# Beginning a local layer's MLP ahead of row 3's layer norm, with the GELU table loaded earlier and row 3's root set between two GELUs

**Profile.** How to read it: one execution, slowest core, us unless ns; L and a number is a source line. 1 busy time by engine, 2 the same in 40 slices (tenths; PEclk the granted TensorE clock), 3 DMA queues, 4 the chain that set the end, 5 groups by cost and what they waited for, 6 DMA issues and landing times.

```text
span 1353.6 us, 30609 instructions
## 1 busy us (share of the span) xinstructions
PE 1155.9 (85%) x11572; PEld 710.7 (53%) x11572; DVE 863.2 (64%) x2306; ACT 887.3 (66%) x2382; POOL 664.8 (49%) x678
## 2 busy tenths in 40 slices
PE   7973177858999999999879899997899879899978
PEld 5431167824555555555434666663566633566643
DVE  4468811357777777777463899894667734666743
ACT  4672011227887888888667788884888852789962
POOL 1021065527676776776240222223988820888820
PEclk8996568979999999999999899998999999999999
DMA  9002124430000000000030222220011100011100
GB/s 335 10 0 62 60 83 161 157 103 0 2 1 1 1 1 1 1 1 1 1 144 1 72 73 73 72 61 33 23 30 29 30 8 0 22 30 25 28 15 31
DMA packets 30336, 60.38 MB, mean 45 GB/s; under 512 B 5443, under 2 KB 17227, under 8 KB 29550
## 3 DMA queue, kind: packets, MB, share of 16 engines
q1 hardware_dynamic: 28142, 56.68, 13.5%
q0 software_dynamic: 2048, 1.74, 0.5%
HBM read 45.36 MB, written 6.55 MB: 38 GB/s over the span
## 4 chain that ended last, share of the span: by engine, by line
PE 61%; ACT 16%; DVE 12%; issue 6%; POOL 2%; another core or an unknown queue 1%; DMA 1%; SPq 0%; ACTq 0%; DVEq 0%; POOLq 0%
ACT win_soft_local L1686 7%; PE bank L1234 5%; PE pair L1180 4%; PE bank L1221 4%; PE bank L1654 4%; PE bank L1635 4%; PE bank L1191 3%; PE bank L2454 3%; PE pair L1645 2%; PE bank L2153 2%; ACT win_sq_local L2235 2%; PE pair L1183 2%; PE bank L1674 2%; PE bank L1666 2%; PE pair L1191 2%
## 5 line engine op out<-in xcount | busy, mean ns | idle before, releaser
L1462 POOL TENSOR_TENSOR rope_part<-rope_part,rope_tab 128x512 f32<-128x512 f32 x64 | 81.5, 1273 | 91.5 <-DVE rope_part L1376 91.5
L2375 POOL TENSOR_TENSOR win_part<-win_part,scaled_tab 128x512 f32<-128x512 f32 x64 | 92.0, 1437 | 64.5 <-DVE win_part L2312 64.3
L1720 POOL TENSOR_TENSOR win_soft_alibi<-win_soft_alibi,win_inv_alibi 128x384 f32<-128x384 f32 x64 | 52.8, 826 | 138.7 <-DVE win_inv_alibi L1709 138.7
L1686 ACT ACTIVATE win_soft_local<-bank,win_neg_max_local,rq 128x128 f32<-128x128 f32 x256 | 114.1, 475 | 0.0
L1221 PEld LDWEIGHTS bank<-ident,soft 128*128 128x128 f32 x640 | 69.6, 140 | 80.0 <-ACT softT L1319 44.0
L1303 ACT ACTIVATE soft<-bank,neg_max 128x256 f32<-128x256 f32 (+3 forms) x224 | 110.9, 511 | 1.0 <-DVE neg_max L1382 0.9
L1221 PE MATMUL bank<-ident,soft 128*128 128x128 f32 x640 | 102.0, 282 | 7.4 <-ACT softT L1319 3.7
L1474 POOL TENSOR_SCALAR soft<-soft,exp_inv 128x128 f32<-128x128 f32 (+1 forms) x128 | 95.4, 762 | 11.0 <-DVE exp_inv L1406 11.0
L278 POOL TENSOR_SCALAR h<-ln_norm,mod 128x512 f32<-128x512 f32 x28 | 24.2, 867 | 153.7 <-DVE ln_norm L262 153.7
L1382 DVE CUSTOM_DVE_ANT_0 bank<-bank,att_mask 128x128 f32<-128x128 f32 (+3 forms) x224 | 98.3, 498 | 0.0
L1319 ACT ACTIVATE softT<-bank 128x512 f32<-128x512 f32 x128 | 77.7, 607 | 9.0 <-PE bank L1221 6.7
(11 more groups left out here) (406 smaller groups left out, 3290.1 us busy)
## 6 DMA issues: line engine op xcount, KB each, us to landing
sloped<-in_alibi_bias SPq DMA_DIRECT2D x22, 384.0 KB, 3.3
moe_w<-in_moe_w SPq DMA_DIRECT2D x8, 960.0 KB
y_tok<-in_moe_w SPq DMA_DIRECT2D x8, 960.0 KB
v_even<-v_odd SPq DMA_DIRECT2D x32, 128.0 KB, 2.2
moe_w<-in_alibi_bias SPq DMA_DIRECT2D x10, 384.0 KB, 3.3
v_even<-v_odd SPq DMA_DIRECT2D x32, 96.0 KB, 2.2
y_dram<-zeros SPq DMA_DIRECT2D x8, 256.0 KB
htok_dram<-htok SPq DMA_DIRECT2D x2, 1024.0 KB
```

Of the source, the lines that this page charges most:

```text
L1462: nc.gpsimd.tensor_tensor(rope_part[2 * piece + 1][:, :], rope_part[2 * piece + 1][:, :], rope_tab[:, 2 * piece + 1, :], ALU.mult).then_in ...
L1686: nc.scalar.activation(a["soft"][u % 2][:, j, :], tile, ACT.Exp, bias=low, scale=rq[:, u % 2, j:j + 1], accum_out=a["sum"][:, u % 2, j:j + ...
L1720: nc.gpsimd.tensor_tensor(a["soft"][u % 2][:, js, :], a["soft"][u % 2][:, js, :], a["inv"][:, u % 2, js].unsqueeze(2).to_broadcast([128, 4 ...
L2375: nc.gpsimd.tensor_tensor(swapped, swapped, scaled_tab[:, 2 * j + 1, :], ALU.mult) \
```

**Old kernel.**

| what | us |
|---|---|
| median of 3 runs | 1360.74 |
| lowest and highest of the 3 | 1355.19, 1364.13 |
| the profiled execution's own time | 1355.46 |
| its span, first to last instruction | 1353.6 |

**Task.**

```python
x = x + o @ wo                        # local attention, windows of 64
h = shift_token(x)                    # half of the channels one token back
h = (h - h.mean(-1)) / sqrt(h.var(-1) + 1e-05) * ln_g + ln_b
h = h @ w1 + b1                       # 128 -> 2 x 341
a, g = split(h, 2)
h = a * gelu(g)
x = x + h @ w2 + b2                   # 341 -> 128
```

**Change tried.** Three things move, in both layers. On ACT, row 3's square and root leave the end of `local_act`; an explicit load of the Gelu table stands there, right behind row 2's root. The square comes behind the first Gelu, and the root (with a load of the Ln and Exp table ahead of it and a load of the Gelu table behind it) comes behind the fourth Gelu, f = 3. On PE, `down(0)` and `up(2)` now come ahead of row 3's variance. On DVE, row 3's `ln_normed`, and in layer 0 `scale_tables`, move from ahead of the MLP to behind the fifth product (f = 4).

```diff
@@ local_act
             ln_root(act, k, 2)
-            ln_squared(act, k, 3)
-            ln_root(act, k, 3)
+            nc.scalar.preload_act_table(ACT.Gelu)
@@ local_dve
             ln_normed(dve, k, 2)
-            ln_normed(dve, k, 3)
@@ ahead of up_bank
+        ROOT_BEHIND = 3
@@ mlp_pe
             up(0)
             ln_centred(pe, 8 + l, 3)
-            up(1)
-            ln_variance(pe, 8 + l, 3)
-            down(0)
-            for f in range(1, 3 * B):
+            for f in range(3 * B):
                 if f + 1 < 3 * B:
                     up(f + 1)
+                if f == 1:
+                    ln_variance(pe, 8 + l, 3)
                 down(f)
@@ mlp_act, behind the Gelu of step f
+                if f == 12 * l:
+                    ln_squared(act, 8 + l, 3)
+                if f == 12 * l + ROOT_BEHIND:
+                    nc.scalar.preload_act_table_set("natural_log_exp_and_others")
+                    ln_root(act, 8 + l, 3)
+                    nc.scalar.preload_act_table(ACT.Gelu)
@@ mlp_dve, behind the product of step f and a row's update
+                    if f == 12 * l + ROOT_BEHIND + 1:
+                        ln_normed(dve, 8 + l, 3)
+                        if l == 0:
+                            scale_tables(dve, 1)
@@ block of the vector engine
                 local_dve(dve, l)
-                if l == 0:
-                    scale_tables(dve, 1)
```

**Estimate beforehand.** PE was taken as the bound, idle at each local layer's seam and then at low clock. Gains of 4.69 in layer 0 and 4.86 in layer 1, together 9.55, off 1360.74 gave 1351.2; range 1345.5 to 1357.0.

**After the run.** The edit saved 0.65% of the run time.

The changed kernel takes 1351.88 us, the median of 13 runs (1345.12 to 1355.5), the one before 1359.49 in 13 runs (1351.47 to 1366.32). The ratio is 0.9935 with a 95% interval of 0.9915 to 0.9955, which is 8.8 us less (6.1 to 11.6); the two medians lie 7.6 apart. 1351.2 was forecast.

The account below looks back on a forecast made before the run.

Parts of the forecast that it names:

- (a): Layer 0's seam: down(0) comes 6.24 earlier, a net gain of 5.38 after the variance's 0.86.
- (b): Behind the seam's gap: the low clock's cost of 1.79 in each layer is taken as gone.
- (c): Row 3's square behind Gelu 0: 0.6 on ACT, hidden; nothing taken, 0.4 a layer kept.
- (d): Row 3's root and two table loads behind Gelu 3: a new stall of 1.23 at down(4) in each layer.
- (e): DVE behind hidden 4, layer 0: ln_normed and scale_tables, 3.05 together, make a second stall of 1.25 at down(5).
- the fall of the clock at the new stalls: Rival: each fall costs up to 1.79; one to three give 1353.0 to 1356.6; chance 0.20.
- The dearer switch: Rival: a table switch on ACT costs more than its row, 7.7 in all, time 1358.9; chance 0.04.
- The loss in layer 1's attention: Rival: layer 0's gain is lost again in layer 1's attention, time 1355.9; chance 0.05.

Follow-up runs that it names:

- e7: The kernel before, with only layer 1's table multiplications moved singly behind f = 5, 7, 8 and 10 of layer 0; no ratio, intervals 39.72 and 39.64.
- e2: The changed kernel with two more table loads behind row 3's root in both layers; ratio to the kernel before 0.995.
- e6: The changed kernel with row 3's root on DVE, no table load between Gelus, and the tables behind f = 7, 8 and 10; ratio to before 0.9914.
- e4: The changed kernel with scale_tables back ahead of layer 0's MLP; no ratio, intervals 35.26 and 34.17.
- e5: The kernel before, unaltered, timed against itself; ratio 0.9996.
- e3: The changed kernel with layer 1's table multiplications placed singly behind f = 5, 7, 8 and 10 of layer 0; ratio to before 0.9889.
- e10: The same kernel as e3, timed again; ratio to before 0.9906.
- e8: The changed kernel again, unaltered; ratio to before 0.9921.

**Why the prediction was right.**

Taken by its own steps:

(a) The early start held to 0.01: down(0) is 4.39 behind up(0), 4.38 was worked out. The load behind row 2's Exp sets it: Gelu 0 starts 1.29 behind the load, and PE has just issued up(1).

(b) The clock's 1.79 a layer is gone in all four executions of the changed kernel; the granted clock stayed at 1.00 over both new stalls. The size was a size of that one profile: 1.9 and 1.6 in the copy of before, 2.6 in e7. The gain against an average execution of before may therefore be somewhat larger than against that profile.

(c) The square under the Gelu table is free, as taken.

(d) The switch between Gelus delays down(4) by 1125.62 - 1121.81 - 2.577 = 1.23, exactly the term. e2 shows that it grows load by load, and e6 that it is gone with the loads and the root: it is ACT's chain between the two Gelus.

(e) The lump on DVE delays down(5) by 1.16 where 1.25 was worked out. The working said nothing of what e4 shows, that the tables had cost as much in their old place under the new order; the sum is not touched by that.

The sum was 9.55, the seams gave 9.22; the small rest is spread over first passes behind a gap, which take about 0.1 more. That the time came out within 0.7 of the forecast is partly luck: it was counted from 1360.74, the median of 3 runs of before, which is 1359.49 in 13.

Of the rivals, the fall of the clock at the new stalls did not come, at 1.07 of idleness, in any of the runs; e2 shows that the place could have lost it, with 3.65 of idleness, in one layer out of two and for 1.66 of PE's time. The dearer switch is refuted by e2. The loss in layer 1's attention seemed to come true in the first profile (3.27) and is not the change's: three further executions of the same kernel took 165.8, 0.5 to 0.9 above before, and e7 had 168.55 in the old order. The argument against that rival, that nothing there depends on when it is reached, was still too short: it left out the clock, with which the attention goes from 165.0 to 168.6, and in both executions of the spread kernel it fell earlier at the attention's start. The forecast of 1351.2 and the range were right for the reason given: 9.22 of the 9.55 were found at the seams, term by term.

**What to carry to other kernels.**

Where an engine that is not the bottleneck does the last row's epilogue ahead of work for which the first row is ready, let the ready work go first: its gain is the gap and what the clock loses behind it. Put the deferred piece where the bottleneck has work ahead, price it as its length minus that slack (here 4.66 between two Gelus against 2.58 a step and what PE had in hand), and hang moved side work in pieces smaller than one step's idleness rather than in a lump. Then add the stage behind to the reckoning: here the 1.1 that the pieces won in the MLP did not show in MLP and attention together. When a span disagrees with a gain, measure the interval between two fixed instructions of the stage before believing either.

**What had not been expected of the hardware.**

Most of the scatter of layer 1's attention, from 165.0 to 168.6 in both kernels and their variants, goes with where the clock falls. Near its start the clock fell in every one of the thirteen profiles. Some 21 to 31 us in, its mean lies between 0.66 and 1.00, some 141 to 160 us in between 0.82 and 1.00. The two longest, the first profile of the changed kernel and e7, are low at both later places; the shortest, e5, is at 1.00 at the first of them and at 0.91 at the second.

What follows a gap in PE is not told by its length alone. Inside the MLP one of 1.07 cost no clock at any of its fourteen places in seven executions (the changed kernel, e3, e4 and e10), 3.65 cost it at one of two, and 4.22 to 5.31 at six of six, between 1.6 and 2.65 from down(0) to down(1). At the start of the attention, a gap of 2.33 or 2.34 was followed by slow passes at once in e10 and 1.5 us later in e8.
